# Slot records stored again in tile order, GpSimd admitted to a stage by its tables, and segment flags as bytes

## The diff under test

The loads of slot records in stages B, C, F and G read a second table, `meta_p`, which holds them in the order of the tile: one run of 112 bytes for each partition instead of four of 28 bytes. Stage A loads them as before and stores each group into `meta_p`. SP raises its semaphore in more steps. GpSimd enters B once A's gathers, records, places and node rows have landed, and C once B's `h` and source records have landed, while the other engines still finish the stage before. The first four groups' records of B, and the source records of C to G, are loaded before the stage's semaphore. `LAG` goes from 8 to 2. In stage C the turn of the gathered rows (TensorE) and the scan (VectorE) come later within a tick. Flags are `uint8` instead of `bfloat16` in DRAM and in SBUF.

```diff
+READY = dict(A=1, B=3, C=5, D=6, E=7, F=8, G=9)
+TABLES = dict(READY, B=2, C=4)
...
+    meta_p = dram("meta_p", (EP, NF), I32)
-    flags_f = dram("flags_f", (EP,), BF16)
-    flags_b = dram("flags_b", (EP,), BF16)
+    flags_f = dram("flags_f", (EP,), U8)
+    flags_b = dram("flags_b", (EP,), U8)
...
-        flag = sb("flag", [FLAG_ROWS, DEPTH, GR], BF16)
+        flag = sb("flag", [FLAG_ROWS, DEPTH, GR], U8)
...
             meta_g = meta_t.rearrange("(g t p) f -> g p t f", p=P, t=T)
+            meta_pg = meta_p.rearrange("(g p t) f -> g p (t f)", p=P, t=T)
             def load_meta(st, sig, g):
-                sp.dma_start(meta[:, st.s, :, :], meta_g[g]).then_inc(sig.sems[st.s], 16)
+                sp.dma_start(meta[:, st.s].rearrange("p t f -> p (t f)"), meta_pg[g]).then_inc(sig.sems[st.s], 16)
...
+            def first_sources(phase, group):
+                settle(sp)
+                for g in range(DEPTH):
+                    load_source(Step(g, g, 0, NG), signals(phase)["source_in"], group(g))
...
 # stage A, SP
-                    free((sg["src_in"], st.back(DEPTH)))
-                    load_meta(st, sg["meta_in"], st.g)
+                    free((sg["src_in"], st.back(DEPTH)), (sg["ids_stored"], st.back(DEPTH)))
+                    sp.dma_start(meta[:, st.s, :, :], meta_g[st.g]).then_inc(sg["meta_in"].sems[st.s], 16)
+                if st := at(2):
+                    sp.wait_ge(*sg["meta_in"].of(st))
+                    settle(sp)
+                    sp.dma_start(meta_pg[st.g], meta[:, st.s].rearrange("p t f -> p (t f)"))\
+                        .then_inc(sg["ids_stored"].sems[st.s], 16)
                 if st := at(3):
                     save(st, sg["own_out"], sg["src_in"], flat(own[:, st.s]), x_own)
+                    if is_last(st):
+                        landed(sg, "ids_stored")
+                        for g in range(DEPTH):
+                            load_meta(Step(g, g, 0, NG), signals("B")["meta_in"], g)
+                        sp.wait_ge(s_places_out, 16)
+                        landed(sg, "copied")
+                        sp.sem_inc(s_phase, 1)
...
 # stage B, SP
                     save(st, sb_["h_stored"], sb_["conv_out"], flat(h[:, st.s2]), h_t)
+                    if is_last(st):
+                        landed(sb_, "ids_stored")
+                        first_sources("C", lambda g: g)
+                        landed(sb_, "h_stored")
+                        sp.sem_inc(s_phase, 1)
...
 # stages C to F, SP, each with the next stage's name
+            landed(sd, "src_in")
+            first_sources("E", lambda g: NG - 1 - g)
             finish(sd, "x2_stored")
...
 # GpSimd
-            pool.wait_ge(s_phase, 2)
+            pool.wait_ge(s_phase, TABLES["B"])
...
-                pool.wait_ge(s_phase, PHASES.index(phase) + 1)
+                pool.wait_ge(s_phase, TABLES[phase])
...
 # stage C, TensorE: moved from the head of the tick to behind e_done
+                    pe.wait_ge(*sc["weighted"].of(st))
+                    if old := st.back(2):
+                        pe.wait_ge(*sc["scanned"].of(old))
+                    turn(pe, 2 + st.s2, xw[:, st.s2]).then_inc(sc["src_turned"].sem, 1)
...
 # stage C, VectorE: moved from the head of the tick to behind ln_aggr
+                if st := at(1):
+                    dve.wait_ge(*sc["src_turned"].of(st))
+                    dve.wait_ge(*sc["flags_in"].of(st))
+                    old = st.back(2)
+                    scan(sc, st, "scanned", seg, s2, psum[2 + st.s2][0:D, :], False, old and sc["conv_done"].of(old))
...
-LAG = 8
+LAG = 2
```

More of the change, by code:

```diff
@@ L18 @@
 BF16 = mybir.dt.bfloat16
+U8 = mybir.dt.uint8
 ALU = mybir.AluOpType
@@ L56 @@
 DMA_SIGNALS = {
-    "A": dict(meta_in=1, x_in=1, src_in=4, own_out=1, copied=1, h_stored=1, x1_stored=1),
+    "A": dict(meta_in=1, ids_stored=1, x_in=1, src_in=4, own_out=1, copied=1, h_stored=1, x1_stored=1),
     "B": dict(meta_in=1, flags_in=1, x_in=1, own_in=1, src_in=4, h_stored=1, x2_stored=1, x3_stored=1,
@@ L249, in gnn_kernel @@
         work = [sb(f"work{i}", [P, C]) for i in range(4)]
-        flag_tile = sb("flag_tile", [P, 2, C], BF16)
+        flag_tile = sb("flag_tile", [P, 2, C], U8)
         meta_all = sb("meta_all", [P, C, NF], I32)
@@ L539, in load_source, with landed @@
                 sp.dma_start(srcs[:, st.s, :, :], source_g[g]).then_inc(sig.sems[st.s], 16)
-            def finish(sg, *names):
+            def landed(sg, *names):
                 for n in names:
@@ L545, in finish, with is_last, is_first @@
                         sp.wait_ge(sg[n].sems[s], sg[n].bases[s] + 16 * sg[n].per * in_slot[s])
+            def finish(sg, *names):
+                landed(sg, *names)
                 sp.sem_inc(s_phase, 1)
+            def is_last(st):
+                return isinstance(st.g, int) and st.g == NG - 1
+            def is_first(st):
+                return isinstance(st.g, int) and st.g < DEPTH
+            def first_sources(phase, group):
+                settle(sp)
+                for g in range(DEPTH):
+                    load_source(Step(g, g, 0, NG), signals(phase)["source_in"], group(g))
             sg = signals("A")
@@ L580, in _ @@
             ticks(sp, NG, LAG + 6, phase_a)
-            sp.wait_ge(s_places_out, 16)
-            finish(sg, "own_out", "copied", "h_stored", "x1_stored")
+            finish(sg, "own_out", "h_stored", "x1_stored")
             sb_ = signals("B")
@@ L589, in phase_b @@
             def phase_b(at):
-                if st := at(0):
+                if (st := at(0)) and not is_first(st):
                     free((sb_["weighted"], st.back(DEPTH)), (sb_["src_in"], st.back(DEPTH)))
@@ L611, in _ @@
             ticks(sp, NG, 7, phase_b)
-            finish(sb_, "h_stored", "x2_stored", "x3_stored", "ids_stored")
+            finish(sb_, "x2_stored", "x3_stored")
             sc = signals("C")
@@ L646, in phase_c @@
                         sp.dma_start(e_t[st.g], e_c[0:D, st.s2, :]).then_inc(sc["e_stored"].sems[st.s], 16)
+                        if is_last(st):
+                            landed(sc, "src_in")
+                            first_sources("D", lambda g: NG - 1 - g)
                     if st := at(7):
@@ L697, in _ @@
             ticks(sp, NG, 2, phase_e)
+            landed(se, "src_in")
+            first_sources("F", lambda g: NG - 1 - g)
             finish(se, "x3_stored")
@@ L716, in phase_f @@
                 if st := at(4):
+                    if is_last(st):
+                        landed(sf, "src_in")
+                        first_sources("G", lambda g: NG - 1 - g)
                     sp.wait_ge(*sf["ln1_act"].of(st))
@@ L830, in _ @@
             own = deep_rows[0]
-            pool.wait_ge(s_phase, 1)
+            pool.wait_ge(s_phase, TABLES["A"])
             def phase_a(at):
@@ L916, in _ @@
             pe.wait_ge(s_numbers, 3)
-            pe.wait_ge(s_phase, 1)
+            pe.wait_ge(s_phase, READY["A"])
             def count(st):
@@ L970, in _ @@
             seg, x2_c, g_c, xo_c = col_tiles[:4]
-            pe.wait_ge(s_phase, 2)
+            pe.wait_ge(s_phase, READY["B"])
             def phase_b(at):
@@ L1013, in _ @@
             seg, ea_c, e_c, h_c = col_tiles[:4]
-            pe.wait_ge(s_phase, 3)
+            pe.wait_ge(s_phase, READY["C"])
             def phase_c(at):
[L1017 to L1021, removed]
                 if st := at(2):
@@ L1051, in _ @@
             sc_c, ex_c, wv_c = head_tiles
-            pe.wait_ge(s_phase, 4)
+            pe.wait_ge(s_phase, READY["D"])
             def phase_d(at):
@@ L1096, in _ @@
             seg, rst, g_c = col_tiles[:3]
-            pe.wait_ge(s_phase, 5)
+            pe.wait_ge(s_phase, READY["E"])
             def phase_e(at):
@@ L1123, in _ @@
                 xs, seg = deep_rows[0], col_tiles[0]
-                pe.wait_ge(s_phase, PHASES.index(phase) + 1)
+                pe.wait_ge(s_phase, READY[phase])
                 def phase_fg(at):
@@ L1153, in _ @@
             x_c, h_c = col_tiles[:2]
-            act.wait_ge(s_phase, 1)
+            act.wait_ge(s_phase, READY["A"])
             act.wait_ge(s_pool_const, 8)
@@ L1199, in _ @@
             seg, x2_c, g_c, xo_c = col_tiles[:4]
-            act.wait_ge(s_phase, 2)
+            act.wait_ge(s_phase, READY["B"])
             act.activation(spread_r[0][:, :, :], spread[:, :, :], ACT.Ln, bias=eps_col[:, 0:1]).then_inc(s_spread_act, 1)
@@ L1238, in _ @@
             seg, ea_c, e_c, h_c = col_tiles[:4]
-            act.wait_ge(s_phase, 3)
+            act.wait_ge(s_phase, READY["C"])
             def phase_c(at):
@@ L1278, in _ @@
             sc_c, ex_c, wv_c = head_tiles
-            act.wait_ge(s_phase, 4)
+            act.wait_ge(s_phase, READY["D"])
             def phase_d(at):
@@ L1316, in _ @@
             seg, rst, g_c = col_tiles[:3]
-            act.wait_ge(s_phase, 5)
+            act.wait_ge(s_phase, READY["E"])
             def phase_e(at):
@@ L1340, in _ @@
```

(18 more changed lines are left out.)

## The program it belongs to

```python
h = relu(segment_sum((x @ W1)[src] * edge_weight, dst) + x @ W1_loop + b1)
h = relu(segment_sum((h @ W2)[src] * edge_weight, dst) + h @ W2_loop + b2)
x = layernorm(x + (x + h) * 0.5)
# attention: score = exp(clip(sum(K[src] * Q[dst] / sqrt(12) * E))), wV / Z by dst
x = layernorm(x + attention(x, src, dst, edge_attr))
x = layernorm(x + relu((x + segment_sum(x[src], dst)) @ W1 + b1) @ W2 + b2)
# mean over the incoming edges, twice, half of each
x = layernorm(x + 0.5 * neigh1 + 0.5 * neigh2)
```

## Baseline

| What | Value |
|---|---|
| Time, median of 3 executions | 4693.46 us (4691.67 to 4700.43) |
| The profiled execution's own time | 4696.7 us |
| Its span | 4695.1 us |
| Busy PE / DVE / ACT / POOL | 2724.9 / 3000.3 / 2262.3 / 3215.7 us |
| Packets of SP's DMA queue (q1) | 754,770, 499.37 MB, 38.4% of 16 engines |
| Loads of `meta` from `meta_t` | 490, 14 KB each |
| Loads of flags, 96 or 112 rows each | 588, 96 or 112 KB each |
| Scan over 96x512 with bf16 flags | 1275 ns each, 485 of them |

### Its profile

One profiled execution on the slowest core, in us unless ns is written; L12 is line 12 of the kernel. 1 busy time (PEld: TensorE's weight loads), 2 busy tenths in 40 slices (PEclk: granted clock), 3 DMA queues, 4 the chain that ended last, 5 costly groups with the idle time before them and its releaser, 6 DMA issues.

```text
span 4695.1 us, 95102 instructions
## 1 busy us (share of the span) xinstructions
PE 2724.9 (58%) x15494; PEld 2037.4 (43%) x15494; DVE 3000.3 (64%) x12233; ACT 2262.3 (48%) x6177; POOL 3215.7 (68%) x3161
## 2 busy tenths in 40 slices
PE   0887576999967877788888677753333111111111
PEld 0777575777756666444444455532222111111111
DVE  2888345777756666699999577755555444444444
ACT  0665464767656666466666345445555211211112
POOL 3776554777757666576664677767777677777777
PEclk9998567999988898899999677765555555555555
DMA  3777985888868788555554455546666433333332
GB/s 78 205 206 184 149 192 154 239 237 235 236 173 218 206 219 212 144 143 141 140 142 121 111 133 136 132 117 175 175 174 176 94 84 81 80 80 79 79 73 53
DMA packets 947731, 704.65 MB, mean 150 GB/s; under 512 B 544486, under 2 KB 882348, under 8 KB 947520
## 3 DMA queue, kind: packets, MB, share of 16 engines
q1 hardware_dynamic: 754770, 499.37, 38.4%
q0 software_dynamic: 100352, 146.21, 17.0%
q10 hardware_dynamic: 92526, 58.22, 4.7%
HBM read 457.84 MB, written 273.29 MB: 156 GB/s over the span
## 4 chain that ended last, share of the span: by engine, by line
issue 31%; PE 20%; POOL 18%; DVE 15%; DMA 8%; ACT 4%; DVEq 1%; POOLq 1%; SPq 1%; ACTq 0%
POOL deep_rows L753 11%; PE bank L377 9%; PE bank L365 6%; POOL out_dram L759 6%; PE bank L383 4%; DMA deep_rows<-x_t,srcs 3%; ACT rows L449 2%; DMA deep_rows<-in_x_dram 2%; DVE ln_st L391 2%; POOL src_rows L753 1%; DMA srcs<-source 1%; DVE deep_cols L1530 1%; DVE ln_mv L403 1%; DVE rows L1541 1%; DVE hot_hi L1557 1%
## 5 line engine op out<-in xcount | busy, mean ns | idle before, releaser
L365 PE MATMUL bank<-ident,deep_rows 128*96 128x128 f32 x4312 | 769.5, 326 | 1453.6 <-DMA deep_rows<-mean_t,srcs 853.9
L753 POOL DMA_INDIRECT deep_rows<-x_t,srcs x1176 | 1215.9, 1034 | 526.2 <-issue 344.2
L449 ACT ACTIVATE rows<-rows,ln_s 128x96 f32<-128x96 f32 x2352 | 905.5, 457 | 1132.4 <-DVE ln_s L434 1109.5
L365 PEld LDWEIGHTS bank<-ident,deep_rows 128*96 128x96 f32 x4312 | 577.0, 151 | 1675.0 <-DMA deep_rows<-mean_t,srcs 665.4
L1530 DVE TENSOR_TENSOR_SCAN cols<-flag,cols,bank 96x512 f32<-96x512 bf16 x485 | 618.1, 1275 | 841.5 <-PE bank L365 788.8
L377 PE MATMUL bank<-L_gnn_W,cols 96*128 96x96 f32 (+1 forms) x3136 | 574.7, 300 | 214.7 <-ACT cols L1332 70.5
L377 PEld LDWEIGHTS bank<-L_gnn_W,cols 96*128 96x128 f32 (+1 forms) x3136 | 470.6, 209 | 374.1 <-issue 183.4
L377 PE MATMUL bank<-L_gnn_W_loop,cols 97*128 97x96 f32 x3136 | 573.3, 302 | 58.8 <-ACT cols L1186 57.6
L753 POOL DMA_INDIRECT deep_rows<-in_x_dram,meta x392 | 399.1, 1018 | 236.5 <-issue 148.8
L753 POOL DMA_INDIRECT deep_rows<-h_t,srcs x392 | 402.7, 1027 | 212.6 <-issue 110.3
L753 POOL DMA_INDIRECT src_rows<-node_t,meta x392 | 397.3, 1013 | 207.9 <-issue 140.5
(11 more groups left out here) (176 smaller groups left out, 4654.8 us busy)
## 6 DMA issues: line engine op xcount, KB each, us to landing
deep_rows<-x_t SPq DMA_DIRECT2D x490, 192.0 KB
x_t<-rows SPq DMA_DIRECT2D x294, 192.0 KB
h_t<-rows SPq DMA_DIRECT2D x196, 192.0 KB
deep_rows<-x_own SPq DMA_DIRECT2D x196, 192.0 KB
x_t<-rows ACTq DMA_DIRECT2D x196, 192.0 KB
flag<-flags_b SPq DMA_DIRECT2D x294, 96.0 KB
x_own<-deep_rows SPq DMA_DIRECT2D x98, 192.0 KB
flag<-flags_f SPq DMA_DIRECT2D x196, 96.0 KB
```

The source lines that it names most:

```text
L365: last = pe.transpose(order(psum[bank][0:D, :])[:, :, t], rows[:, t, :], ident[:, :])
L449: last = act.activation(result[:, t, :], y[:, t, :], ACT.Identity, bias=sc[:, st.s2, 6, t:t + 1], scale=sc[:, st.s2, 5, t:t + 1])
L753: pool.indirect_dma_start(out=tile, out_offset=None, in_=table, in_offset=bass.IndirectOffsetOnAxis(ap=index, axis=0), bounds_check=table. ...
```

## Measured

The kernel now needs 2.2% less time.

The kernel after takes 4589.3 us (median of 4 executions, 4586.47 to 4596.3), the kernel before 4693.35 us (4, 4691.67 to 4700.43). The ratio is 0.9778, with a 95% interval of 0.9761 to 0.9795: faster by about 104 us. The profiled execution took 4587.65 us, its span is 4586.0 us.

What follows compares the result with a forecast made beforehand. No single engine bounds the kernel: E, F and G go by GpSimd, D by VectorE, so A, B and C must give the gain. Terms 40+25+18+8+30+12 = 133 us gave 4560 us, between 4480 and 4630.

Steps and rivals of the forecast that it cites:

- C has no full engine ... I give it 30 us, for loads that land sooner.: Stage C: its 392 gathers take 585 us against a floor of 510; sooner-landing loads gain 30 us.
- B ... gets perhaps 8 us: Stage B, bound by TensorE: record loads shrinking from 512 packets to 128 gain perhaps 8 us.
- 40 us: Stage A: a lag of two removes most of VectorE's 48.8 us counting wait; shorter drain is the same gain.
- about 25 us: Start of stage B: GpSimd's early entry hides B's fill, about 25 us of the 572.
- about 18 us: Start of stage C: GpSimd's early entry hides about 18 us of a gap of 34.63.
- about 3 us at each of four starts, 12 in all: Starts of D to G: first source records loaded ahead save 12 us in all, of gaps of 14 to 47.
- A scan's 1275 ns ... looks like the recurrence, so its time should stay.: VectorE's scans: byte flags halve flag traffic, but 1275 ns for 512 steps stays.
- D, E, F and G keep their time.: D goes by VectorE, E to G by GpSimd; the change speeds up neither, only first source records help.
- the strongest way to end slower: Byte scans cost 15% more: D 38 us longer, C's chain 1 us a group; A's and B's gains lost; 4760 us.

## Afterwards

### Why the prediction was right, and where its terms were not

Lengths of stages here run from one instruction's first start in the stage to its last, and a stage's start is the time from the last such mark of the stage ahead to the first of this one.

The direction, the time (4560 us forecast, 4589.3 measured) and the range, 4480 to 4630 us, were right. That the time fell into the range was in part luck: with the whole change but the old order in C the ratio was 0.9878, which on 4693.35 us is 4636 us (4623 to 4649 by its interval), at the range's upper end or past it. The main cause of the measured gain is one that the forecast left out of its sum: in stage C the turn of the gathered rows and the scan were moved from the head of the tick to behind work that doesn't need them. Put alone into the kernel before, this took 46 us off (ratio 0.9901, interval 0.9875 to 0.9927); taken alone out of the changed kernel, it gave 47 us back (ratio 0.9878 in place of 0.9778), and C went from 542.4 to 591.4 us. The earlier start of stage A (32 us lost with the lag put back to 8) and GpSimd's early entry (17 us when undone) are the next two. With 47 they make 96 of 104 us; each of the three is a difference of ratios that is uncertain by some 15 us.

*"C has no full engine ... I give it 30 us, for loads that land sooner."* This is the step that failed: the forecast gave the gain in C to the loads, and the reorder nothing. C gained 44.3 us (586.7 to 542.4), but not by its loads: with the old record loads put back, the kernel kept its ratio (0.9781), and with the order undone but small loads kept, C took 591.4 us at a DMA share of 0.73. A share of 0.80 had been read as contention, while the trace of the kernel before said otherwise: in nearly every tick, 64 of 66 in a window, VectorE weighed rows and then stood still until TensorE had turned those same rows. In a window of 400 us the scan waited 108.0 us for turned rows, and GpSimd in turn 57.7 us for the weighed buffers and for source records. The forecast named the later scan only as a way to get slower, by a longer chain. In a software pipeline a longer chain costs only at the ends; what counts is the loop that the engines close in one tick.

How this loop let go is argued from the traces, not isolated further: TensorE's and VectorE's moves were made together in both runs. Shown is that the scan's wait for the turn fell from 1.64 to 1.24 us a group while a group went from 6.06 to 5.56 us, and that what paces C now is again a loop of the two: scan, convolution, edge product, turn, scan. In the 400 us looked at, the convolution waited for the scan 52 times in 72 groups and the scan for the turn 70 times. GpSimd is nearly full, 390.9 of 400 us busy or issuing, but nobody in C waited for its gathers. One part isn't separated: the mean granted clock of TensorE in these windows, between its levels of 1.2 and 2.4 GHz, rose from 0.89 to 0.93, and its busy time a group fell from 4.85 to 4.49 us, in work that lies in the loop. With the old order put back the clock was 0.88, with the new order alone 0.93, so it goes with the order; how much of the gain comes through it is open.

*"B ... gets perhaps 8 us" from record loads.* B took 4.6 us less, and neither records nor flags explain it: with either put back B was 531.9 and 536.6 us long. B is bound by TensorE (367.77 of 400 us busy before, 367.94 after, at a clock of 1.00, which is the 2.4 GHz level), so loads bought nothing that shows. The 4.6 us may be scatter: lengths of B in six variants lay between 531.9 and 536.6 us, and the 536.6 are also those of the kernel before with nothing but C's order changed.

*"40 us" for the lag.* The forecast took most of VectorE's wait of 48.8 us in the counting. Mechanism right, size a little high. The first mark of A came 31.4 us earlier and its last 31.2 us earlier; the lag put back alone cost 32 us. The wait fell from 48.8 to 16.0 us, and with the lag put back it was 48.1 us again: 33 us is what this term should have been. A's length did not change, so the steps between its first and last group go by something that the lag doesn't touch.

*"about 25 us" and "about 18 us" for GpSimd's early entry into B and C.* Measured 9.1 and 8.9 us by the marks. The forecast took the whole of B's fill, or half of the gap ahead of C, as hidden. But an early gather hides only itself: weighing, turn, scan and convolution still wait until the old stage's last store has landed. B's fill is still 23.2 us, C's 31.5. In C most of the gain isn't the entry's: with the entry late again, C's first mark came 33.1 us in, 1.6 more than with it, and 7 less than the 40.4 of the kernel before. The new order alone brought it to 37.8 us. For the 5 us between, the source records loaded ahead are the likely cause, which was not tested.

*"about 3 us at each of four starts, 12 in all", for records loaded ahead.* The starts of D, E, F and G came 1.6, 1.6, 2.1 and 2.0 us sooner, 7.3 in all. A load of records was ahead of the gather only for its issue and landing; GpSimd still waits 45.40 us ahead of E (47.13 before).

*"A scan's 1275 ns ... looks like the recurrence, so its time should stay."* Right: 1275 ns with bytes and with bf16, the mean of 485 scans. In D, where VectorE's instructions follow each other without a gap, the scans' means are lower by about 34 ns in the kernel after (1258 for 1292 ns), but so are those of neighbours that read no flags (672 for 703 ns), and D kept its length. The Trainium skill, "DVE: opcode table, instruction layouts, handler registers and perf-mode slots", section "6. Datapath and trigger behaviour", says that the built-in scan feeds its result back to an earlier stage and "runs at half throughput"; the equal times agree with a cost that lies in the feedback and not in the type that is read.

*D, E, F and G keep their time.* Their lengths stayed within 0.2 us in D, F and G. E differed by 4.0 us, though nothing in the change makes its gathers shorter, and took from 501.0 to 507.0 us in the variants, so this much is scatter between single traces.

Of the strongest way to end slower, scans over bytes that cost 15% more and a longer chain in C, nothing came: no scan grew, and C's later scan helped. Its 4760 us is not added up there; 4693 + 38 + 98 less the 60 us of gains that it doesn't call lost (the entry into C, C's loads, the four starts) is 4769.

### What to carry to other kernels

Where a stage runs slower than its busiest engine, look for an instruction that follows right behind the one that feeds it by way of another engine, and put independent work between the two. That was worth 46 us here, where 18% fewer packets in the DMA queue showed in no time. Then follow the chain again: the loop that closes next may run through the same two engines. A high DMA share is no bound by itself: ask whether the waits in the stage end on a transfer. Nor is a nearly full engine one: ask whether anybody waits for it. And price an early start by what the first result still has to wait for, not by the idle time of the engine that starts.

### What the runs showed of the hardware

Small runs were cheap. In the kernel after, fetching a record in four runs of 28 bytes rather than one of 112 added 150,528 packets to SP's queue, and the queue's time on the 16 engines went from 36.0% of 4586.0 us to 36.8% of 4578.4 us. Times 16 that is about 540 us more, by estimate some 3.6 ns for each packet added, while a packet of this queue takes 43 ns on average (26,415 us over 618,354). The Trainium skill, "DMA: Bandwidth & Descriptors", section "Why small descriptors are slow (HBM only)", names a fixed overhead for each packet; here such an overhead was too small to move the time (ratio 0.9781 with the small runs, 0.9778 without).

GpSimd's indirect DMA slowed where the stage got faster. For the gathers from `h_t` one took 1023 and 1027 ns in the two kernels with the old order in C, and 1064 to 1080 ns in the six with the new order. The median stayed at 1.00 us: 109 of 392 took over 1.05 us in the kernel after, and 50 in the kernel before. With some 0.3 us of issue behind each, four of them are about 5.5 us, close to the 5.56 us a group that C now takes, though no weighing there waited for a gather. Why some take longer was not tested.

Two chips can differ by stage. Stage A took 574.8 to 580.7 us in four kernels timed on one chip, on which the kernel before took 4675.75 us, and 593.6 to 595.4 us in two kernels timed on another (4696.17 us) and in the kernels before and after as first measured, with a lag of 2 and of 8 on either side. A, at a DMA share of 0.82, can't be compared between them, and what differs was not looked into; C with the new order differed by less, 539.3 to 548.6 us over all.
